# Cross attention in a decoder kernel: value products in query halves, paired scores, even key chunks, and the maxima turned by ScalarE

### Which function is being tuned?

```python
def _L0_xattn_ref(x, y, wq, bq, wk, bk, wv, bv, wo, bo):
    N_HEADS, HEAD_DIM = 16, 8
    q = x @ wq.T + bq                       # x: (1, 1024, 128)
    k = y @ wk.T + bk                       # y: (1, 6404, 96)
    v = y @ wv.T + bv
    # each reshaped to (B, heads, rows, 8)
    score = jnp.einsum('bhqd,bhkd->bhqk', q, k) / jnp.sqrt(HEAD_DIM)
    attn = jax.nn.softmax(score, axis=-1)
    out = jnp.einsum('bhqk,bhkd->bhqd', attn, v)
    return out.transpose(0, 2, 1, 3).reshape(B, SQ, E) @ wo.T + bo

x = _layernorm(x + _L0_attn_ref(x, ...))
x = _layernorm(x + _L0_xattn_ref(x, ctx_768, ...))
x = _layernorm(x + _L0_ffn_ref(x, ...))
...                                         # the second layer: three more sublayers
```

### Which lines change?

Four things change. A chunk of keys for the ticks is 496 columns wide (12 of them, and one of 452) where it was 512 (12, and one of 260). In a step, the two heads' scores of the second key tile stand next to each other, as those of the first did, and the value step is split into two halves of 256 queries, one after each tick. The transposed maxima are copied out of PSUM by ScalarE, after the 95th exponential of a unit, where VectorE did it between two maxima. And the transpose no longer takes a slot of its own in the sequence of PSUM buffers: it goes into the buffer of the next unit's first tick once that is reduced, and the third tick waits for the copy.

```diff
--- before.py
+++ after.py
@@ -58,6 +58,8 @@
 PROBS = 12
 EXPS = 2 * KT
 FLIP_AT = 2
+TICK = 496
+FLIP_EXP = 4 * ((TICKS - AHEAD) // 2) + 2
 VSTEPS = -(-KT // 2)
 VCHUNKS = -(-VSTEPS * P // HALF)
 VTICKS = 4 * VCHUNKS
@@ -983,6 +985,7 @@
          "q_ps", "q_full", "q_top", "q_low", "v_ps", "v_sb", "v_ones", "scores", "probs",
          "values", "max_ps", "max_done", "hl_ready", "rows_in", "sums_out", "atr", "fold_ps", "folded", "divided"))
     acp = [m.sem(f"at_acp{i}") for i in range(2)]
+    flip_ps = m.sem("at_flip_ps")
     mt_ready, keys_in, q0_ps, q0_full, q_split, q_second = (m.sem("at_" + n) for n in ("mt_ready", "keys_in", "q0_ps", "q0_full", "q_split", "q_second"))
     q_stacked = [m.sem(f"at_q_stacked{g}") for g in range(NPAIR)]
     image = ImageStart(m, ctx)
@@ -997,17 +1000,17 @@
 
     def slot(u, n):
 
-        return u * TICKS + n + (u - 1 + (n >= FLIP_AT) if u else 0)
+        return u * TICKS + n
 
     def flip_slot(u):
-        return slot(u + 1, FLIP_AT) - 1 if u + 1 < NU else slot(u, TICKS - 1) + 1
+        return slot(u + 1, 0) if u + 1 < NU else slot(u, TICKS - 2)
 
     def score_bank(u, e):
         return LAST[e % 6] if u == NU - 1 else S[e % 3]
 
     def bank_chunk(n):
         c = n // 4
-        return c, c * HALF, min(HALF, KV - c * HALF)
+        return c, c * TICK, min(TICK, KV - c * TICK)
 
     def sync(sp):
         def deliver(u):
@@ -1059,6 +1062,8 @@
                     pe.wait_ge(q_stacked[g], STACK)
             if s >= 2:
                 pe.wait_ge(max_done, s - 1)
+            if u and n == FLIP_AT:
+                pe.wait_ge(mt_ready, u)
             for h in range(2):
                 ins = nc.tensor.matmul(A[s % 2][:, h, 0:width],
                                        x.qs[64 * h:64 * h + SPLIT_ROWS, g, hf * HALF + qt * P:hf * HALF + (qt + 1) * P],
@@ -1067,10 +1072,10 @@
 
         def flip(u):
             s = flip_slot(u)
-            pe.wait_ge(max_done, s - 1)
+            pe.wait_ge(max_done, s + 1)
             pe.wait_ge(hl_ready, u + 1)
             nc.tensor.transpose(A[s % 2][0:16, 0, 0:P // 2].bitcast(BF16), hl[:].rearrange("p a b c -> p (a b c)"),
-                                m.identb[:]).then_inc(max_ps, 1)
+                                m.identb[:]).then_inc(flip_ps, 1)
 
         def fold(u):
 
@@ -1088,8 +1093,8 @@
                 max_tick(u, n)
                 if u and n == FLIP_AT - 1:
                     flip(u - 1)
-                if u == NU - 1 and n == TICKS - 1:
-                    flip(u)
+            elif n == FLIP_AT - 1:
+                flip(u - 1)
             ticks += 1
 
         def score(u, t, h):
@@ -1098,26 +1103,29 @@
             if u == NU - 1 and e >= 6:
                 pe.wait_ge(probs, n - 5)
             elif u == NU - 1 and e >= 3:
-                pe.wait_ge(max_done, flip_slot(u) + 1)
+                pe.wait_ge(max_done, NU * TICKS)
             elif n >= 3:
                 pe.wait_ge(probs, n - 2)
             rows = slice(64 * h, 64 * h + SPLIT_ROWS + 2)
             nc.tensor.matmul(score_bank(u, e), x.ks[g % 2][rows, t * P:(t + 1) * P],
                              x.qs[rows, g, hf * HALF:(hf + 1) * HALF], start=True, stop=True).then_inc(scores, 1)
 
-        def value_step(u, j):
+        def value_step(u, j, part):
             n0 = u * EXPS + 4 * j
             tiles = range(2 * j, min(2 * j + 2, KT))
-            pe.wait_ge(probs, n0 + 2 * len(tiles))
-            if u and j == 0:
-                pe.wait_ge(sums_out, u)
+            cols = slice(0, HALF) if part is None else slice(part * HALF // 2, (part + 1) * HALF // 2)
+            if part != 1:
+                pe.wait_ge(probs, n0 + 2 * len(tiles))
+                if u and j == 0:
+                    pe.wait_ge(sums_out, u)
             for t in tiles:
                 for h in range(2):
                     k = 2 * (t % 2) + h
                     v = t * VW + (2 * (u // 2) + h) * (HD + 1)
-                    ins = nc.tensor.matmul(PV[32 * k:32 * k + 32, :], vs[:, v:v + 32], x.prob[:, (n0 + 2 * (t % 2) + h) % PROBS, :],
-                                           start=t < 2, stop=t >= KT - 2)
-            ins.then_inc(values, 1)
+                    ins = nc.tensor.matmul(PV[32 * k:32 * k + 32, cols], vs[:, v:v + 32], x.prob[:, (n0 + 2 * (t % 2) + h) % PROBS, cols],
+                                           start=t < 2 and part != 1, stop=t >= KT - 2 and part != 0)
+            if part != 0:
+                ins.then_inc(values, 1)
 
         def attend(u, j):
             tiles = range(2 * j, min(2 * j + 2, KT))
@@ -1125,18 +1133,19 @@
             score(u, tiles[0], 1)
             if u < NU - 1:
                 next_tick()
+                if u or j:
+                    value_step(*((u, j - 1) if j else (u - 1, STEPS - 1)), 0)
             if len(tiles) > 1:
                 score(u, tiles[1], 0)
+                score(u, tiles[1], 1)
             if u < NU - 1:
                 next_tick()
-            if len(tiles) > 1:
-                score(u, tiles[1], 1)
-            if j:
-                value_step(u, j - 1)
-            elif u:
-                value_step(u - 1, STEPS - 1)
-            if u == NU - 1 and 4 <= j < 4 + NU - 1:
-                fold(j - 4)
+                if u or j:
+                    value_step(*((u, j - 1) if j else (u - 1, STEPS - 1)), 1)
+            else:
+                value_step(*((u, j - 1) if j else (u - 1, STEPS - 1)), None)
+                if 4 <= j < 4 + NU - 1:
+                    fold(j - 4)
 
         def value_tile(t):
             i = t // 4
@@ -1178,7 +1187,7 @@
                 pe.wait_ge(x.ones_in[u // 2], 32)
             for j in range(STEPS):
                 attend(u, j)
-        value_step(NU - 1, STEPS - 1)
+        value_step(NU - 1, STEPS - 1, None)
         fold(NU - 1)
         pe.wait_ge(divided, NU)
         for t in range(TT):
@@ -1231,6 +1240,13 @@
                 keys.top(act, EARLY_KEYS + i)
                 keys.middle(act, EARLY_KEYS + i)
             value_rows(i)
+        def flip(u):
+            act.wait_ge(flip_ps, u + 1)
+            if u:
+                act.wait_ge(rows_in, 32 * u)
+            nc.scalar.activation(mt[:], A[flip_slot(u) % 2][0:16, 0, 0:P // 2].bitcast(BF16), ACT.Copy).then_inc(mt_ready, 1)
+
+        flip(0)
         for u in range(NU):
             for e in range(EXPS):
                 n = u * EXPS + e
@@ -1241,6 +1257,8 @@
                 nc.scalar.activation(x.prob[:, n % PROBS, :], score_bank(u, e), ACT.Exp, scale=scale).then_inc(probs, 1)
                 if u and e == 3:
                     sums(u - 1)
+                if u + 1 < NU and e == FLIP_EXP:
+                    flip(u + 1)
         sums(NU - 1)
         act.wait_ge(atr, 2)
         nc.scalar.activation(attT[:, HALF:NT], m.ps[:, 1, :], ACT.Copy).then_inc(acp[1], 1)
@@ -1255,19 +1273,12 @@
 
         def maxima(u):
             dve.wait_ge(max_done, slot(u, TICKS - 1) + 1)
+            if u:
+                dve.wait_ge(mt_ready, u)
             m.dve(dve, nc.vector.tensor_reduce(top[:], mx[:, u % 2], AX.X, ALU.max))
             t2 = top[:].rearrange("p (h q) -> p h q", h=2)
             m.dve(dve, nc.vector.tensor_scalar(hl[:, :, 0, :], t2, -1.0, None, ALU.mult))
             nc.vector.scalar_tensor_tensor(hl[:, :, 1, :], t2, -1.0, hl[:, :, 0, :], ALU.mult, ALU.subtract).then_inc(hl_ready, 1)
-
-        def flip(u):
-            s = flip_slot(u)
-            dve.wait_ge(max_ps, s + 1)
-            if u:
-                dve.wait_ge(rows_in, 32 * u)
-            nc.vector.tensor_copy(mt[:], A[s % 2][0:16, 0, 0:P // 2].bitcast(BF16)).then_inc(mt_ready, 1)
-            dve.wait_ge(mt_ready, u + 1)
-            dve.sem_inc(max_done, 1)
 
         def fold(u):
             g, hf = u // 2, u % 2
@@ -1300,11 +1311,8 @@
             for n in range(TICKS):
                 if u == 0 and n in (6, 10):
                     split_queries((n - 6) // 4)
-                if u and n == FLIP_AT:
-                    flip(u - 1)
                 max_tick(u, n)
             maxima(u)
-        flip(NU - 1)
         image.sizes(dve)
         for u in range(NU):
             if u == NU - 1:
```

### What did one profiled run look like?

The page is one execution under the profiler, slowest core; times in us unless marked ns, Lnnn a source line. Parts: engine busy times, 40 slices in busy tenths (PEclk is TensorE's granted clock), DMA queues, the critical chain, the costliest instruction groups (busy, mean ns, idle before and its releaser), DMA issues. The chain is left out here.

```text
span 1890.1 us, 27270 instructions
## 1 busy us (share of the span) xinstructions
PE 1759.4 (93%) x10145; PEld 524.7 (28%) x10150; DVE 1511.9 (80%) x1838; ACT 1178.5 (62%) x2118; POOL 274.8 (15%) x218
## 2 busy tenths in 40 slices
PE   6989999999999999999999997999879999999698
PEld 3332222222222222222222223334532222222333
DVE  5889999999999999999999956595685676763644
ACT  3328888888888888888888896663253323234422
POOL 2310000000000000000000010703433333337000
PEclk9659999999999999999999997999989999999799
DMA  3204010020020100200230002120100000000010
GB/s 96 26 10 50 3 20 9 1 27 1 1 27 2 19 10 1 27 1 1 28 79 1 1 1 79 34 71 9 45 1 1 1 0 1 1 20 1 0 31 31
DMA packets 23692, 36.39 MB, mean 19 GB/s; under 512 B 6508, under 2 KB 18382, under 8 KB 22783
## 3 DMA queue, kind: packets, MB, share of 16 engines
q1 hardware_dynamic: 23560, 34.65, 9.7%
HBM read 22.55 MB, written 0.52 MB: 12 GB/s over the span
## 5 line engine op out<-in xcount | busy, mean ns | idle before, releaser
L1253 DVE TENSOR_REDUCE at_mx_sb<-ps 128x2 f32<-128x1024 f32 (+1 forms) x832 | 945.4, 1180 | 61.7 <-PE ps L1063 51.1
L1241 ACT ACTIVATE ca_prob_sb<-ps 128x512 f32<-128x512 f32 x1632 | 844.2, 607 | 155.5 <-PE ps L1105 154.6
L1105 PE MATMUL ps<-ca_qs_sb,ca_ks_sb 50*128 50x512 bf16 x1632 | 453.4, 385 | 11.9 <-ACT ca_prob_sb L1241 4.4
L1118 PE MATMUL ps<-ca_prob_sb,ca_vs_sb 128*32 128x512 f32 x3264 | 444.7, 607 | 4.3 <-ACT ca_prob_sb L1241 3.4
L1063 PE MATMUL ps<-ca_ks_sb,ca_qs_sb 48*128 48x512 bf16 (+1 forms) x1664 | 329.2, 388 | 9.2 <-DVE at_mx_sb L1253 7.6
L1105 PEld LDWEIGHTS ps<-ca_qs_sb,ca_ks_sb 50*128 50x128 bf16 x1632 | 111.4, 94 | 503.2 <-ACT ca_prob_sb L1241 442.8
L2637 ACT ACTIVATE vl_prob_sb<-ps 128x1024 f32<-128x1024 f32 x104 | 104.7, 1006 | 227.9 <-PE ps L2527 219.7
L2649 DVE TENSOR_REDUCE vl_mx_sb<-ps 128x2 f32<-128x1024 f32 (+1 forms) x112 | 125.8, 1141 | 53.2 <-PE ps L2505 53.2
L2751 POOL TENSOR_TENSOR vl_total_sb<-vl_total_sb,vl_prob_sb 128x512 f32<-128x512 f32 x96 | 139.2, 1450 | 173.1 <-ACT vl_prob_sb L2637 173.1
L444 POOL PARTITION_ALL_REDUCE im_wsc_sb<-is_sums_sb x1 | 0.5, 490 | 979.2 <-DVE is_sums_sb L437 979.2
L1063 PEld LDWEIGHTS ps<-ca_ks_sb,ca_qs_sb 48*128 48x128 bf16 x1664 | 85.8, 95 | 156.5 <-DVE at_mx_sb L1253 137.8
(11 more groups left out here) (505 smaller groups left out, 1392.1 us busy)
## 6 DMA issues: line engine op xcount, KB each, us to landing
ca_ks_sb<-im_work_sb SPq DMA_DIRECT2D x14, 306.0 KB
mi_weights_sb<-m_w SPq DMA_DIRECT2D x16, 256.0 KB, 3.1
ca_ks_sb<-im_work_sb SPq DMA_DIRECT2D x14, 204.0 KB
im_work_sb<-ctx_T SPq DMA_DIRECT2D x1, 2401.5 KB, 13.0
mi_even_sb<-c_even SPq DMA_DIRECT2D x1, 2048.0 KB, 9.2
mi_anchors_sb<-c_odd SPq DMA_DIRECT2D x1, 2048.0 KB, 8.8
mi_anchors_sb<-c_odd_back SPq DMA_DIRECT2D x1, 2048.0 KB, 7.6
ca_ao_sb<-ctx_rows SPq DMA_DIRECT2D x3, 576.0 KB, 11.7
```

The costliest lines, as they stand in the source:

```text
L1105: nc.tensor.matmul(score_bank(u, e), x.ks[g % 2][rows, t * P:(t + 1) * P], x.qs[rows, g, hf * HALF:(hf + 1) * HALF], start=True, stop=True ...
L1118: ins = nc.tensor.matmul(PV[32 * k:32 * k + 32, :], vs[:, v:v + 32], x.prob[:, (n0 + 2 * (t % 2) + h) % PROBS, :], start=t < 2, stop=t >= ...
L1241: nc.scalar.activation(x.prob[:, n % PROBS, :], score_bank(u, e), ACT.Exp, scale=scale).then_inc(probs, 1)
L1253: nc.vector.tensor_reduce(mx[:, u % 2].rearrange("p (h t) c -> p h t c", h=2)[:, :, qt, c:c + 1], A[s % 2][:, :, 0:width], AX.X, ALU.max). ...
```

### How fast was the old version?

| what | value |
|---|---|
| median time (lowest to highest of 3) | 1898.83 us (1890.28 to 1899.11) |
| the profiled execution | 1891.93 us, its span 1890.1 us |
| busy over the span: PE, VectorE, ScalarE | 1759.4, 1511.9, 1178.5 us |
| 240 to 600 us, busy of 360 us: PE, VectorE, ScalarE | 348.29, 339.62, 303.55 us |
| 600 to 1000 us, busy of 400 us: PE, VectorE, ScalarE | 388.10, 379.10, 338.03 us |
| granted TensorE clock from 180 to 1100 us | 1.00 |

### What was expected?

The prediction took VectorE to bound 15 of 16 cross-attention half heads. It expected 2.3 us saved in each, times 15 about 35 us, with the last half head and later stages unchanged: 1864 us, between 1846 and 1888 us.

### Faster or slower?

New time over old: 0.9594, so faster.

The changed kernel takes 1819.3 us (median of 4, 1816.01 to 1820.3) and the kernel before 1898.97 us: a ratio of 0.9594, 95% interval 0.9573 to 0.9615. That is 80 us by the medians and 73.6 us between the two profiled executions, in both cases more than twice the 35 us forecast.

A forecast was written before the change was run, and what follows sets the result against it.

The forecast's parts named there:

- VectorE sets the pace: Cross attention, 15 of 16 half heads: VectorE's idle time, 3.3 us each, about 50 us, is all the change can win.
- Even chunks: Key chunks of the ticks: removes four short ticks TensorE could not refill in time, 1.1 us per half head.
- the turn of the maxima: It leaves VectorE's queue, where the wait was 0.93 us; the third tick waits for ScalarE's copy instead, perhaps 0.5 us.
- TensorE was to keep up: Pair 0.22 us, tick the same, half value step 0.5 to 0.6 us: 1.04 to 1.14 us against VectorE's 1.17 us.
- the feared case: Split value products load weights twice, a half costs 0.75 us, TensorE sets the pace, near 1960 us; slower by over 0.5%: 0.12.
- fewer short stalls: Between ticks: stalls shrink as TensorE no longer does two ticks close together, then a whole 1.0 us value step; no separate size.
- the idle time before the maxima: VectorE in 12 half heads: idles 27.1 + 13.0 us before the maxima, 3.3 us each, nearly all for TensorE.

### Why was the prediction right on the direction and wrong on the size?

- **The step that failed: VectorE sets the pace, so its 3.3 us of idle time per half head (a unit), about 50 us, are all that the change can win.** The kernel before was paced by a round of TensorE and ScalarE of 2.39 us per step of two key tiles. Scores have three PSUM banks, so the fourth score of a step waits until the exponential of the first has freed one: first score to its exponential 0.42 us, from there to the fourth score 0.65 us, that score 0.32 us, and the whole value step queued behind it 1.00 us. With the maxima cut to half their columns VectorE's busy time fell from 263.39 to 149.31 us in 280 us, and the step stayed at 2.39 us; a half head still took 62.15 of 63.14 us. The busy time was no floor either: the changed half head takes 58.43 us, less than the 59.4 us for which the maxima were counted busy in it before.
- **The main cause of the gain is the split of the value step.** Half of it now runs ahead of the score that waits for its bank, and only half behind it, so the long round is shorter. Worked out from the measured parts it is 0.42 + 0.65 us, 0.53 us for the waiting score and the tick behind it, and 0.57 us for the half value step, or 2.17 us, just under the 2.20 us of TensorE's own work in a step. With TensorE's old order alone put back (scores unpaired, the whole value step last in the step), the rest of the change kept, a half head took 63.33 us and the whole kernel 0.9999 of the time before. With the split kept and the pairing undone it took 58.98 us; with the pairing kept and the split undone 67.38 us, as the second tick then joined the round (2.60 us). Whether the whole value step ahead of the waiting score would do as well was not tried.
- **Even chunks were to win 1.1 us per half head: wrong.** Chunks of 512 put back in the changed kernel cost 0.10 us per half head. In the kernel before VectorE did wait at the short ticks, but a waiting engine that does not set the pace has nothing to give back; in the new order VectorE idles before all its maxima for 0.7 us per half head with chunks of 512 and 0.4 us with chunks of 496, so there is little to win.
- **At the turn of the maxima a wait of 0.93 us was to become perhaps 0.5 us: about right in size.** With the copy by VectorE in a slot of its own put back in the new order a half head took 0.30 us more. In the old order the copy by ScalarE and the even chunks together came to nothing.
- **TensorE was to keep up, barely, at 1.04 to 1.14 us per tick: right.** Its round of two scores, a tick and half a value step is 1.10 us, with the half value step at 0.57 us against the 0.5 to 0.6 us forecast and the 0.75 us of the feared case; the tick took 0.30 us where 0.22 us and a gap were put down. A step takes 2.205 us, twice that round, and two maxima at their closest take 2 x 1.098 us, so TensorE and VectorE are now nearly tied.
- The sum: 15 half heads times 4.71 us make 71 of the 80 us, where 2.3 us each were forecast. Of those 2.3 us, 1.1 us were for even chunks and some 0.4 us for the turn, which leaves some 0.8 us for fewer short stalls in TensorE's new order; that order brought nearly everything. So the right direction was in part luck: the two parts that were given most of the gain bring nothing without it. Also, the idle time before the maxima was called nearly all TensorE's, where the rows give 32.5 of 40.1 us; the sum does not hang on it.

The Trainium skill (Perfetto Trace Analysis, section Identifying the Most-Contended Engine) says "The most-contended engine is the one with highest occupancy", and to improve that one first. In this stage that pointed at VectorE among the engines it judges by occupancy, with 94% busy (263.39 of 280 us), and cutting its work left the step alone; here the measurement decides against the rule.

### What carries over to other kernels?

When two engines both look nearly full, add up the round that returns to itself: from an instruction through the buffer it fills, the engine that frees it, the next instruction that waits for that buffer, and everything queued behind it in order, back to the start. If that sum equals the measured period to the hundredth (2.39 us here), it sets the pace, and a long piece of work should be taken out from behind the wait, by halves if need be. A quick sign is that the instructions of the engine under suspicion shift against each other while the period stays: from the start of one maximum to the next it was 1.141 + 1.249 us with 1024 columns, 1.108 + 1.282 us with 992 and 0.608 + 1.782 us with 512, each time 2.39 us.

### What did the runs show of the hardware that was not expected?

- Two maxima overlap at their seam: one of 992 columns is booked with 1.187 us, yet starts follow each other after 1.098 to 1.103 us when the next tick is ready. If it comes late, that overlap is lost and the profile books it as busy time. So VectorE's busy time for the maxima fell from 945.4 to 922.3 us with the same number of columns to reduce; with TensorE's old order put back it was 946.9 us, and with chunks of 512 put back in the new order 918.8 us, so it goes with the order and not with the chunks. The Trainium skill (Perfetto Trace Analysis, section Optimizing Scalar/DVE Operations) says that the write-acknowledgement half of an instruction's profiled overhead overlaps with the next instruction; this trace agrees that there is an overlap, of some 0.09 us, and does not show what it is made of.
- Splitting a value step doubles its weight loads (from 8 to 16 in a step) and costs little: 0.57 us for 256 queries against 1.00 us for 512, so 0.14 us per step.
